# Row maxima taken over every fourth query, and the row written by a DMA from their own tile

## The chip, the core and the metric

The kernel runs on one core of a Trainium2 chip. The metric is the device time of one launch in microseconds (us). TensorE (PE in the views, PEld for its weight loads) multiplies; VectorE (DVE), ScalarE (ACT) and GpSimd (POOL) work on elements; SyncE (SP) issues the DMAs. Matmuls write PSUM, everything else lies in SBUF. About 0.2% is what a measurement of this kernel can tell from no change.

## The reference

Eight images of 512 channels by 1024 positions go through two attention layers.

```
xn   = group_norm(x, 32 groups)                      # layer 0
q, k, v = split(einsum('bchw,oc->bohw', xn, qkv_w))   # 8 heads of 64 channels
attn = softmax(einsum('bct,bcs->bts', q * scale, k * scale))
h    = einsum('bts,bcs->bct', attn, v)
x    = einsum('bchw,oc->bohw', h, proj_w) + proj_b + x
q = Wq x + bq ;  k = Wq x + bq ;  v = Wv x + bv       # layer 1, one head of 64 channels
x = gamma * (v . softmax(q . k)) + x
```

All is float32. The kernel splits each operand in a high part and a low rest (tiles with h and l in their names), and multiplies high by high, high by low and low by high.

## The kernel before

**One image.** A prologue makes the transposed values (`v`, 8 tiles of 128 positions) and q and k of heads 0 and 1 (`qk`). Then come 8 heads of 8 steps (h, j); a step handles 128 keys against 1024 queries. After head 7 a tail projects the heads to channels (`proj` for the first two pairs of heads, `out` for the last two), layer 1 makes its q and k (`g`) and values (`v1`), and 16 steps of layer 1 follow. Then the next image's prologue.

**One step on PE (L1215 to L1243).** In this order: the first half of a maximum tile (1 matmul, L1099), scores of the next step (4, L1115 and L1116), a first unit, the high part of exp(scores) times v (4, L1163 and L1164) with the second half of the maximum tile inside, the low part of the step before (2, L1174), a second unit. A unit is 3 matmuls, a quarter of one projection to q and k (`qk`), or of `proj`; `units` says which step takes which. A maximum tile is q (128 queries as weights) by k (512 keys): its row maximum is subtracted from the scores, as a 65th row of `q_lm` against a row of ones in `k_h1` (L1116). Maxima run 11 steps ahead (`MAX_AHEAD`), so that those of head h+1 are complete at step (h, 4).

**How the maxima become a row.** VectorE reduces each half tile (`row_max`, L822, or L820 where both halves lie in one pair), then both halves of all 8 tiles (`full_max`, L828) into `mx`, queries on partitions. PE transposes `mx` (L1111), ScalarE copies 8 rows of 128 with a sign change to `row` (L587), SP's DMA writes them into `q_lm` (L411). For heads 1 to 7 this stands in step (h-1, 5).

**PSUM.** Scores use `s0` and `s1` in turn, so scores of step j+1 wait until VectorE's `exp_lo` of step j-1 (L867) has emptied the bank. `acc` collects a head. `m0` takes q and k and the projections, and the transposes; `m1` takes both halves of each maximum tile in turn.

**VectorE in a step (L902 to L921).** First half's reduction, `exp_lo`, second half's reduction, and at j = 1 and 4 the low parts of k and q (`lo_qk`, L806 and L809). At j = 5 the order is: first half, `full_max`, second half, and only then `exp_lo`. Each engine runs its list in the order written.

**The tail.** At (7, 4) and (7, 5) VectorE divides head 7 by its denominators in pieces of 256 columns (L893, L894); pieces 2 and 3 follow the last product, with `add_out` (L927) between them. The bank of `out` (m, 1) for m = 0, 1 is that of (m, 0) and waits for `add_out`. In layer 1 the denominators lie in `s1`, where VectorE's reciprocal of the last ones (L1004) reads them; the next prologue's second `v` tile needs that bank.

Of the kernel before, what the change touches and what calls it, by code (L numbers as in the profile page):

```python
# [7 lines left out]
B, C, N = 8, 512, 1024  # L8
P = 128
KT = C // P  # L10
ST = N // P
HEADS = 8
# [25 lines left out]
    ("max", 0, 6), ("max", 0, 7), ("v", 6), ("row", 0), ("max", 1, 0), ("v", 7), ("max", 1, 1), ("max", 1, 2),  # L38
# [21 lines left out]
PIECES = tuple(slice(i * N // 4, (i + 1) * N // 4) for i in range(4))  # L60


def units(h, j):

    first = second = None
    if h + 2 < HEADS:
        first = {0: ("qk", h + 2, 0, 1), 1: ("qk", h + 2, 0, 3), 3: ("qk", h + 2, 1, 1), 4: ("qk", h + 2, 1, 3)}.get(j)
        second = {0: ("qk", h + 2, 0, 2), 2: ("qk", h + 2, 1, 0), 3: ("qk", h + 2, 1, 2)}.get(j)
    if j == ST - 1 and h + 3 < HEADS:
        second = ("qk", h + 3, 0, 0)  # L70
    if h in (4, 5):
        first = {6: ("proj", h - 4, 0, 1), 7: ("proj", h - 4, 1, 1)}.get(j, first)
        second = {5: ("proj", h - 4, 0, 0), 6: ("proj", h - 4, 1, 0)}.get(j, second)
    if h == 6 and 1 <= j <= 4:
        what = ("proj", 2 + (j - 1) // 2, (j - 1) % 2)
        first, second = (*what, 0), (*what, 1)
    return first, second
# [22 lines left out]
def place(what):  # L100
# [8 lines left out]
    if kind == "row":  # L109
        return "m1" if what[1] == 0 else "acc" if what[1] == HEADS else "m0"  # L110
# [5 lines left out]
def psum_uses():  # L116
# [10 lines left out]
    for what in PROLOGUE:  # L127
        add(what)
    add(("s", 0, 0))
    add(("qk", 2, 0))  # L130
    for h in range(HEADS):
        add(("pv", h))
        for j in range(ST):
# [4 lines left out]
            if j == 5 and h + 1 < HEADS:  # L138
                add(("row", h + 1))
# [6 lines left out]
    for what in LAYER1:  # L146
        if what[0] != "v1b":
            add(("v1", what[1]) if what[0] == "v1a" else what)
# [9 lines left out]
DVE_LINKS = 9  # L158
# [23 lines left out]
def set_of(p):  # L182

    return (0, 1, 2, 0)[p]


def attention_kernel(nc, x, wqk, wv, wv1, wp, wq1, pb, norm_w, norm_b, bv1, bq1, gamma, group, ident, out):
    with ExitStack() as ctx:
# [30 lines left out]
        w_p_0 = sb("w_p", [P, 2, C], F32R)  # L219
        w_qk = [sb(f"w_qk{i}", [P, 2, KT, P], F32R) for i in range(2)]  # L220
# [11 lines left out]
        row = sb("row", [ST, P], F32R)  # L232
        mx_half = [sb(f"mx_half{i}", [P, ST, NH]) for i in range(2)]
        mx = sb("mx", [P, P])
# [21 lines left out]
        tail_scaled, tail_hi, tail_lo = sem("tail_scaled"), sem("tail_hi"), sem("tail_lo")  # L256
        v_hi, mid_hi, mid_lo = sem("v_hi"), sem("mid_hi"), sem("mid_lo")
        wqk_loaded = [sem(f"wqk_loaded{i}") for i in range(2)]
        wv_loaded, wp_loaded = sem("wv_loaded"), sem("wp_loaded")
# [77 lines left out]
        def _(sp):  # L337
            sp.sem_inc(out_done, 16)
            sp.sem_inc(row_back, 16)
            sp.sem_inc(wv_loaded, 16)  # L340
# [49 lines left out]
            def load_wv(src):  # L390
                sp.dma_start(w_v[:].bitcast(F32), src.rearrange("p a (k n) -> p a k n", k=KT)).then_inc(wv_loaded, 16)
# [17 lines left out]
            def max_row(im, h):  # L409
                wait_drained(im, ("row", h))  # L410
                sp.dma_start(  # L411
                    q_lm[slot_of(h)][D : D + 1, :].rearrange("o (t p) -> o t p", p=P).bitcast(F32), row[:].bitcast(F32)
                ).then_inc(row_back, 16)

            def prologue(im):
# [6 lines left out]
                max_row(im, 0)  # L422
# [14 lines left out]
            def image(b, image_x, image_out, next_x):  # L437
                for h in range(HEADS):
# [3 lines left out]
                    if h < LAST:  # L442
                        max_row(b, h + 1)
# [14 lines left out]
                    if h == 6:  # L458
                        wait_filled(b, ("proj", KT - 1, 1))
                        load_wp(2)  # L460
                        load_wp(3)
                    if h == LAST:
                        load_wv(v1_hl)
                if next_x is not None:
                    wait_filled(b, ("out", KT - 1, 1))
                    sp.dma_start(x_in[:], next_x).then_inc(x_loaded, 16)
                    load_wp(0)
                    wait_filled(b, ("g", 1))
                    load_wqk(0)
                max_row(b, HEADS)  # L470
# [10 lines left out]
            load_wp(0)  # L481
# [9 lines left out]
        def _(pool):  # L491
# [3 lines left out]
            nc.gpsimd.memset(k_h1[0][:].bitcast(F32), 1.0)  # L495
            nc.gpsimd.memset(k_h1[1][:].bitcast(F32), 1.0).then_inc(ones_set, 1)
# [17 lines left out]
            def image(b, last):  # L514
# [32 lines left out]
        def _(act):  # L547
# [34 lines left out]
            def max_row(im, h):  # L582
                wait_filled(im, ("row", h))
                act.wait_ge(row_back, 16 + 16 * (im * (HEADS + 1) + h))
                pair = pair_of(("row", h))
                ps = bank["acc"][:, half(0)] if pair == "acc" else misc(pair)
                nc.scalar.activation(row[:], ps[0:ST, 0:P], ACT.Copy, scale=-1.0).then_inc(drained[pair], 1)  # L587

# [14 lines left out]
            def prologue(im, steps):  # L603
                for what in steps:
                    if what[0] == "v":
# [4 lines left out]
                    if what[0] == "row":  # L610
                        max_row(im, 0)
# [16 lines left out]
            def image(b, last):  # L628
# [10 lines left out]
                def tail_hi_piece(i):  # L639
# [5 lines left out]
                    nc.scalar.activation(hh[0][r, c], hf[r, c], ACT.Copy).then_inc(tail_hi, 1)  # L645

                for h in range(HEADS):
                    for j in range(ST):
                        i = h * ST + j
                        split = {1: (h + 2, 0), 4: (h + 2, 1)}.get(j) if h + 2 < HEADS else None  # L650
# [6 lines left out]
                        if j == 5 and h < LAST:  # L657
                            max_row(b, h + 1)
# [732 lines left out]
```

## Time and profile before

| what | value |
|---|---|
| time, median of 3 runs (lowest to highest) | 3035.84 us (3035.77 to 3036.43) |
| the profiled execution: its time, its span | 3036.74 us, 3035.0 us |
| granted TensorE clock, mean of the span | 0.998 of full speed |
| PE busy, PEld busy | 96%, 76% of the span |
| DVE, ACT, POOL busy | 70%, 57%, 14% |
| DMA engines busy | 18% |
| PE instructions | 12456 matmuls and as many weight loads |

The span is the part of the profiled execution that the trace covers; 1.7 us lie around it. A matmul's row in the timeline begins when it is issued and ends when its last result has left the array, so that the rows of a dense stream overlap. How far apart rows begin is what the stream costs. The time in square brackets at a row's end is how long the engine had no row before it, and who ended that.

### The profile page before, as it was taken

How to read it: one execution, taken by the hardware profiler on the slowest of the kernel's cores; microseconds unless marked ns; L12 is line 12 of the kernel's file. 1: busy time of each engine (PE TensorE's matmuls, PEld its weight loads, DVE VectorE, ACT ScalarE, POOL GpSimd, SP SyncE). 2: the span in 40 equal slices, each digit the busy share in tenths (PEclk: the TensorE clock that was granted, in tenths of full speed). 3: DMA queues.
4: the chain of work that ended last, by engine and by line, in shares of the span. 5: the costliest groups of instructions: out<-in, count | busy, mean ns of one | idle time of the engine just before them, and what ended most of it. 6: DMA issues, size and time to landing. Idle time of an engine off the chain costs nothing.

```text
span 3035.0 us, 32897 instructions
## 1 busy us (share of the span) xinstructions
PE 2919.6 (96%) x12456; PEld 2309.4 (76%) x12456; DVE 2126.0 (70%) x2815; ACT 1735.9 (57%) x2211; POOL 419.0 (14%) x245
## 2 busy tenths in 40 slices
PE   5999999999999999999999999999999999999998
PEld 4777777777777787777877778777787777777776
DVE  5777667776677766777667776677757777577773
ACT  3777437664377643776447764476535765357653
POOL 2011011120111101111101111011110111101111
PEclk9999999999999999999999999999999999999999
DMA  7111111111121111212112121121211212112010
GB/s 289 56 46 64 70 49 56 46 63 70 49 73 33 60 70 49 74 32 77 53 50 76 37 93 42 45 67 39 91 42 46 67 39 91 42 49 74 25 46 28
DMA packets 67405, 187.31 MB, mean 62 GB/s; under 512 B 22256, under 2 KB 23088, under 8 KB 64688
## 3 DMA queue, kind: packets, MB, share of 16 engines
q1 hardware_dynamic: 67248, 185.21, 18.3%
q8 instruction: 99, 1.62, 0.2%
q14 instruction: 58, 0.48, 0.1%
HBM read 138.81 MB, written 28.02 MB: 55 GB/s over the span
## 4 chain that ended last, share of the span: by engine, by line
PE 84%; DVE 9%; ACT 4%; issue 3%; DMA 1%; SPq 0%; POOL 0%; POOLq 0%; DVEq 0%; ACTq 0%
PE ps_s L1115 8%; PE ps_s L1116 8%; PE ps_misc L1099 7%; PE ps_acc L1163 7%; PE ps_acc L1164 6%; PE ps_acc L1174 6%; PE ps_misc L1049 6%; PE ps_misc L1051 5%; PE ps_misc L1050 5%; PE ps_s L1049 3%; PE ps_s L1051 3%; PE ps_s L1050 3%; PE ps_misc L1303 2%; PE ps_misc L1304 2%; PE ps_misc L1319 2%
## 5 line engine op out<-in xcount | busy, mean ns | idle before, releaser
L591 ACT ACTIVATE eh<-ps_s 128x1024 fp32r<-128x1024 f32 (+1 forms) x640 | 601.8, 940 | 686.5 <-PE ps_s L1116 682.9
L867 DVE TENSOR_TENSOR el<-ps_s,eh 128x1024 fp32r<-128x1024 f32 (+1 forms) x640 | 709.9, 1110 | 265.2 <-PE ps_acc L1319 160.9
L822 DVE TENSOR_REDUCE mx_half<-ps_misc 128x1 f32<-128x512 f32 x960 | 653.6, 686 | 331.2 <-PE ps_misc L1099 323.1
L594 ACT ACTIVATE ps_s<-ps_s 128x1024 f32<-128x1024 f32 (+1 forms) x640 | 596.1, 931 | 0.0
L1163 PE MATMUL ps_acc<-eh,vh 128*128 128x512 f32 x1024 | 404.8, 395 | 1.6 <-ACT hf L632 1.6
L1164 PE MATMUL ps_acc<-eh,vl 128*128 128x512 f32 x1024 | 401.5, 392 | 0.0
L1115 PE MATMUL ps_s<-q_hh,k_hl 128*128 128x512 f32 x896 | 358.4, 400 | 25.1 <-DVE el L867 25.1
L1116 PE MATMUL ps_s<-q_lm,k_h 65*128 65x512 f32 x896 | 355.3, 397 | 0.0
L1174 PE MATMUL ps_acc<-el,vh 128*128 128x512 f32 x1024 | 313.5, 396 | 0.0
L1099 PE MATMUL ps_misc<-k_hl,q_hh 128*128 128x512 f32 x704 | 274.5, 403 | 3.7 <-DVE mx_half L822 3.4
L569 ACT ACTIVATE vh<-ps_s 128x512 fp32r<-128x512 f32 x128 | 76.6, 598 | 335.7 <-PE ps_s L1051 335.7
L1049 PE MATMUL ps_misc<-xh,w_qk 128*128 128x512 f32 x576 | 228.8, 397 | 10.8 <-DVE xl L781 9.4
L1163 PEld LDWEIGHTS ps_acc<-eh,vh 128*128 128x128 f32 x1024 | 193.0, 188 | 48.0 <-ACT hf L632 8.3
L1051 PE MATMUL ps_misc<-xh,w_qk 128*128 128x512 f32 x576 | 226.5, 393 | 0.0
L1164 PEld LDWEIGHTS ps_acc<-eh,vl 128*128 128x128 f32 x1024 | 192.9, 188 | 43.8
L1050 PE MATMUL ps_misc<-xl,w_qk 128*128 128x512 f32 x576 | 225.6, 392 | 0.0
L1115 PEld LDWEIGHTS ps_s<-q_hh,k_hl 128*128 128x128 f32 x896 | 169.1, 189 | 71.5 <-DVE el L867 37.3
L1174 PEld LDWEIGHTS ps_acc<-el,vh 128*128 128x128 f32 x1024 | 188.0, 188 | 43.8
L1049 PE MATMUL ps_s<-w_v,xh 128*128 128x512 f32 x512 | 201.0, 392 | 1.9 <-DVE hf L1004 1.9
L1051 PE MATMUL ps_s<-w_v,xl 128*128 128x512 f32 x512 | 199.4, 389 | 0.0
L1050 PE MATMUL ps_s<-w_v,xh 128*128 128x512 f32 x512 | 199.4, 389 | 0.0
L1116 PEld LDWEIGHTS ps_s<-q_lm,k_h 65*128 65x128 f32 x896 | 169.5, 189 | 35.0
(160 smaller groups left out, 4618.8 us busy)
## 6 DMA issues: line engine op xcount, KB each, us to landing
w_qk<-qk_hl SPq DMA_DIRECT2D x70, 512.0 KB, 3.6
w_v<-v_hl SPq DMA_DIRECT2D x15, 2048.0 KB, 8.6
x_in<-in_x SPq DMA_DIRECT2D x8, 2048.0 KB, 8.3
x_mid<-in_x SPq DMA_DIRECT2D x8, 2048.0 KB, 10.6
out<-x_mid SPq DMA_DIRECT2D x16, 1024.0 KB, 4.3
k_h<-k_hl SPq DMA_DIRECT2D x48, 256.0 KB, 3.4
w_p<-p_hl SPq DMA_DIRECT2D x16, 512.0 KB, 4.1
x_r<-rden_row SPq DMA_DIRECT2D x32, 256.0 KB, 3.4
```

Source lines behind the costliest of these rows:

```text
L591: nc.scalar.activation(eh[i % 2][:, 0:width], src, ACT.Exp, scale=scale).then_inc(e_hi, 1)
L594: nc.scalar.activation(src, src, ACT.Exp, scale=scale).then_inc(e_full, 1)
L822: drain(nc.vector.reduce_max(mx_half[h % 2][:, t, n : n + 1], misc(pair), AX_X), what)
L867: nc.vector.tensor_tensor(el[i % 2][:, 0:width], src, eh[i % 2][:, 0:width].bitcast(F32), ALU.subtract).then_inc(emptied, 1)
L1049: nc.tensor.matmul(ps, w_high, m_high, start=start, stop=False)
L1050: nc.tensor.matmul(ps, w_high, m_low, start=False, stop=False)
L1051: return nc.tensor.matmul(ps, w_low, m_high, start=False, stop=stop)
L1115: nc.tensor.matmul(ps, k_hl[s][:, keys], q_hh[s][:, half(n)], start=True, stop=False)
L1116: return nc.tensor.matmul(ps, k_h1[h % 2][0 : D + 1, keys], q_lm[s][0 : D + 1, half(n)], start=False, stop=True)
L1163: nc.tensor.matmul(bank["acc"][:, half(n)], head_v(vh, h, key), moving, start=key == 0, stop=False)
L1164: last = nc.tensor.matmul(bank["acc"][:, half(n)], head_v(vl, h, key), moving, start=False, stop=False)
L1174: last = nc.tensor.matmul(bank["acc"][:, half(n)], head_v(vh, h, key), el[i % 2][:, half(a)], start=False, stop=key == ST - 1,)
```

## The change

The name of the change speaks of maxima, but the diff carries more, for it bundles what had been rearranged around them.

1. **Maxima.** A tile takes the queries t // 4 * 512 + t % 4 + 4 p, so its 128 weights lie 4 floats apart. `mx` is two tiles of 128 x 8; a row of 4 neighbours belongs to 4 neighbouring queries, and two DMAs per head write the row of half a head each, straight from `mx`. Transposes (9 an image), the copies to `row` and that tile are gone; `k_h1` holds -1. `full_max` runs in halves, at steps (h, 1) and (h, 5).

```diff
-                    last = nc.tensor.matmul(
-                        ps, q_hh[s][:, t * P : (t + 1) * P], k_hl[s][:, half(n)], start=True, stop=True
-                    )
+                    queries = slice(t // QT * HALF + t % QT, (t // QT + 1) * HALF, QT)
+                    last = nc.tensor.matmul(ps, q_hh[s][:, queries], k_hl[s][:, half(n)], start=True, stop=True)
...
-                fill(nc.tensor.transpose(ps[:, 0:P], mx[:], eye[:]), what)
...
-            def max_row(im, h):
-                wait_drained(im, ("row", h))
+            def max_row(im, h, n):
+
+                sp.wait_ge(max_ready, NH * (im * (HEADS + 1) + h) + n + 1)
                 sp.dma_start(
-                    q_lm[slot_of(h)][D : D + 1, :].rearrange("o (t p) -> o t p", p=P).bitcast(F32), row[:].bitcast(F32)
+                    q_lm[slot_of(h)][D : D + 1, half(n)].bitcast(F32), mx[h % 2][:, n * QT : (n + 1) * QT].bitcast(F32)
                 ).then_inc(row_back, 16)
```

2. **Steps.** Each step of heads 0 to 4 but the first has one unit (before: two in steps 0 and 3, none in 5 and 6). On VectorE, `exp_lo` of step 5 moves ahead of the second half's reduction; in step 1 the low part of q and the second half's reduction go ahead of `exp_lo`. The first pairs' projections move to steps (5, 6) and (6, 0) to (6, 4); two of the eight, (0, 1) and (1, 1), go to the tail.

```diff
-        first = {0: ("qk", h + 2, 0, 1), 1: ("qk", h + 2, 0, 3), 3: ("qk", h + 2, 1, 1), 4: ("qk", h + 2, 1, 3)}.get(j)
-        second = {0: ("qk", h + 2, 0, 2), 2: ("qk", h + 2, 1, 0), 3: ("qk", h + 2, 1, 2)}.get(j)
...
+        first = {0: ("qk", h + 2, 0, 3), 4: ("qk", h + 2, 1, 3)}.get(j)
+        second = {1: ("qk", h + 2, 1, 0), 2: ("qk", h + 2, 1, 1), 3: ("qk", h + 2, 1, 2)}.get(j)
+    if h + 3 < HEADS and j >= 5:
+        second = ("qk", h + 3, 0, j - 5)
```

VectorE, head 1 of the first image, steps 4 to 6 of the kernel before. `mx_half` is a half tile's maximum, `mx` the full one, `el` is `exp_lo`, the rows on `k_hl` and `q_lm` are the low parts:

```order
L867 TENSOR_TENSOR el<-ps_s,eh 128x1024 [waits pv_done,e_full]
L822 TENSOR_REDUCE mx_half<-ps_misc 128x1 [waits m1_filled]
L806 TENSOR_TENSOR k_hl<-ps_misc,k_hl 64x512 [waits k_hi]
L809 TENSOR_TENSOR q_lm<-ps_misc,q_hh 64x512 [waits q_hi]
L822 TENSOR_REDUCE mx_half<-ps_misc 128x1 [waits m1_filled]
L828 TENSOR_REDUCE mx<-mx_half 128x8 [waits m1_drained]
L822 TENSOR_REDUCE mx_half<-ps_misc 128x1 [waits m1_filled]
L867 TENSOR_TENSOR el<-ps_s,eh 128x1024 [waits pv_done,e_full]
```

The same place in the changed kernel:

```order
L896 TENSOR_TENSOR el<-ps_s,eh 128x1024 [waits pv_done,e_full]
L849 TENSOR_REDUCE mx_half<-ps_misc 128x1 [waits m1_filled]
L830 TENSOR_TENSOR k_hl<-ps_misc,k_hl 64x512 [waits k_hi]
L836 TENSOR_TENSOR q_lm<-ps_misc,q_hh 64x512 [waits q_hi]
L849 TENSOR_REDUCE mx_half<-ps_misc 128x1 [waits m1_filled]
L856 TENSOR_REDUCE mx<-mx_half 128x4 [waits m1_drained]
L896 TENSOR_TENSOR el<-ps_s,eh 128x1024 [waits pv_done,e_full]
```

The second reduction of step 5 now stands behind `el`. In step 1 it is the other way round in the changed kernel:

```order
L830 TENSOR_TENSOR k_hl<-ps_misc,k_hl 64x512 [waits k_hi]
L849 TENSOR_REDUCE mx_half<-ps_misc 128x1 [waits m1_filled]
L856 TENSOR_REDUCE mx<-mx_half 128x4 [waits m1_drained]
L836 TENSOR_TENSOR q_lm<-ps_misc,q_hh 64x512 [waits q_hi]
L849 TENSOR_REDUCE mx_half<-ps_misc 128x1 [waits m1_filled]
L896 TENSOR_TENSOR el<-ps_s,eh 128x1024 [waits pv_done,e_full]
```

There the low part of k was made in step 0, and `el` comes last.

3. **Tail.** Head 7's first 512 columns are divided in four pieces of 128, at (7, 4) to (7, 7). Between the products of the last step and the second half's last pair PE has other work (`TAIL`); the last piece's low part moves from POOL to VectorE. `w_p` of pairs 0 and 2 stays in SBUF; layer 1's value weights load in parts, the last quarter after (1, 1, 1).

```diff
+TAIL = (
+    (3, 0, 2), (2, 1, 2), (3, 1, 2), (0, 0, 3), (1, 0, 3), (2, 0, 3), (3, 0, 3),
+    (0, 1, 0), (0, 1, 1), (0, 1, 2), (1, 1, 0), (1, 1, 1), (1, 1, 2), (0, 1, 3), (1, 1, 3), (2, 1, 3), (3, 1, 3),
+)
...
+                        load_wv1(0)
+                        sp.wait_ge(wp1_read, b + 1)
+                        load_wv1(1)
```

4. **Layer 1 and prologue.** ScalarE copies the last denominators out of `s1` and VectorE inverts the copy. The prologue's last `v` tile is in halves (`va`, `vb`), and it ends with three units of q and k of head 2, not one. The last two maximum tiles of layer 1 stand earlier, and its first scores stand inside the last `v1` tile.

```diff
-    ("max", 0, 6), ("max", 0, 7), ("v", 6), ("row", 0), ("max", 1, 0), ("v", 7), ("max", 1, 1), ("max", 1, 2),
+    ("max", 0, 6), ("max", 0, 7), ("v", 6), ("max", 1, 0), ("va", 7), ("max", 1, 1), ("vb", 7), ("max", 1, 2),
...
-    ("max", HEADS, 3), ("v1a", 4), ("max", HEADS, 4), ("v1b", 4), ("max", HEADS, 5), ("v1a", 5), ("max", HEADS, 6),
-    ("v1b", 5), ("max", HEADS, 7), ("v1", 6), ("row", HEADS), ("v1", 7),
+    ("max", HEADS, 3), ("v1a", 4), ("max", HEADS, 4), ("v1b", 4), ("max", HEADS, 5), ("max", HEADS, 6), ("v1a", 5),
+    ("max", HEADS, 7), ("v1b", 5), ("v1a", 6), ("v1b", 6), ("v1a", 7), ("s1",), ("v1b", 7),
...
-                wait_filled(b, ("den", 1))
-                nc.vector.reciprocal(hf[:, half(1)], bank["s1"][:, half(0)]).then_inc(drained["s1"], 1)
                 dve.wait_ge(drained["s1"], use(b, ("den", 1), done=1))
+                link(nc.vector.reciprocal(hf[:, half(1)], hf[:, half(0)]))
```

## Rows read from the trace of the kernel before

**Rows 1.** The page: the chain that ended last, by engine

```profile
PE 84%; DVE 9%; ACT 4%; issue 3%; DMA 1%; SPq 0%; POOL 0%; POOLq 0%; DVEq 0%; ACTq 0%
```

**Rows 2.** Chain in order of time (start, us, what): last denominators of two images

```profile
1154.43 3.37 DVE hf L1004
1527.73 3.37 DVE hf L1004
```

**Rows 3.** Timeline of PE (start, us, what): a dense stretch, 24 matmuls apart

```profile
414.02 0.39 PE L1049 MATMUL ps_misc<-xh,w_qk 128*128 128x512 f32 x1
...
419.46 0.39 PE L1049 MATMUL ps_s<-w_v,xh 128*128 128x512 f32 x1
```

**Rows 4.** Timeline of PE: fourth image, head 1, steps 5 and 6

```profile
1245.71 0.47 PE L1099 MATMUL ps_misc<-k_hl,q_hh 128*128 128x512 f32 x1
...
1247.05 0.40 PE L1099 MATMUL ps_misc<-k_hl,q_hh 128*128 128x512 f32 x1
1248.09 0.50 PE L1115 MATMUL ps_s<-q_hh,k_hl 128*128 128x512 f32 x1 [0.64 <-DVE el L867]
1248.43 0.40 PE L1116 MATMUL ps_s<-q_lm,k_h 65*128 65x512 f32 x1
```

**Rows 5.** Timeline of DVE at the same place

```profile
1244.28 0.68 DVE L809 TENSOR_TENSOR q_lm<-ps_misc,q_hh 64x512 fp32r<-64x512 f32 x1
...
1245.49 0.15 DVE L828 TENSOR_REDUCE mx<-mx_half 128x8 f32<-128x16 f32 x1
1246.21 0.69 DVE L822 TENSOR_REDUCE mx_half<-ps_misc 128x1 f32<-128x512 f32 x1 [0.57 <-PE ps_misc L1099]
1246.82 1.22 DVE L867 TENSOR_TENSOR el<-ps_s,eh 128x1024 fp32r<-128x1024 f32 x1
1247.95 0.68 DVE L822 TENSOR_REDUCE mx_half<-ps_misc 128x1 f32<-128x512 f32 x1
```

**Rows 6.** Timeline of PE: stalls in heads 4 and 6

```profile
1335.60 0.50 PE L1049 MATMUL ps_misc<-hh,w_p 128*128 128x512 f32 x1 [0.82 <-ACT row L587]
...
1380.18 0.47 PE L1099 MATMUL ps_misc<-k_hl,q_hh 128*128 128x512 f32 x1 [0.42 <-DVE mx_half L822]
```

**Rows 7.** Timeline of PE: stalls in head 7 and in the tail

```profile
1419.74 0.50 PE L1115 MATMUL ps_s<-q_hh,k_hl 128*128 128x512 f32 x1 [1.23 <-DVE el L867]
...
1431.49 0.50 PE L1049 MATMUL ps_misc<-x_r,w_p 128*128 128x512 f32 x1 [1.24 <-DVE x_mid L927]
```

**Rows 8.** Timeline of DVE: the first piece of head 7

```profile
1416.22 1.75 DVE L893 RECIPROCAL hf<-ps_acc 64x256 f32<-64x256 f32 x1 [0.50 <-PE ps_acc L1174]
1418.00 0.43 DVE L894 TENSOR_TENSOR hf<-ps_acc,hf 64x256 f32<-64x256 f32 x1
```

**Rows 9.** Timeline of PE: stalls in a prologue and before layer 1's first step

```profile
1157.84 0.50 PE L1049 MATMUL ps_s<-w_v,xh 128*128 128x512 f32 x1 [0.27 <-DVE hf L1004]
...
1190.16 0.33 PE L1111 MATMUL ps_misc<-eye,mx 128*128 128x128 f32 x1 [0.39 <-DVE mx L828]
...
1195.71 0.50 PE L1049 MATMUL ps_misc<-xh,w_qk 128*128 128x512 f32 x1 [0.17 <-DVE mx_half L822]
...
1468.96 0.50 PE L1303 MATMUL ps_misc<-eh,vh 128*128 128x512 f32 x1 [0.44 <-DVE vl L800]
```

**Rows 10.** Groups of DVE by line: a reduction of both halves at once

```profile
L820 DVE TENSOR_REDUCE mx_half<-ps_acc 128x2 f32<-128x1024 f32 x96 | 116.4, 1213 | 0.0
```

**Rows 11.** Groups of PE by line: the transposes in `m0` and `m1`, 64 of 72

```profile
L1111 PE MATMUL ps_misc<-eye,mx 128*128 128x128 f32 x64 | 17.8, 279 | 3.1 <-DVE mx L828 3.1
```

**Rows 12.** Timeline of PEld: two loads behind matmuls of 4 columns

```profile
1482.30 0.19 PEld L1115 LDWEIGHTS ps_s<-q_hh,k_hl 128*128 128x128 f32 x1
1482.41 0.19 PEld L1116 LDWEIGHTS ps_s<-q_lm,k_h 65*128 65x128 f32 x1
```

**Rows 13.** DMA issues by line: KB each, median us to landing

```profile
den_c<-hf SPq DMA_DIRECT2D x56, 4.0 KB, 2.0
w_v<-p_hl SPq DMA_DIRECT2D x8, 512.0 KB, 5.3
```

More of the change, by code:

```diff
@@ L11 @@
 ST = N // P
+QT = ST // 2
 HEADS = 8
@@ L127, in psum_uses @@
     for what in PROLOGUE:
-        add(what)
+        if what[0] not in ("vb", "row"):
+            add(("v", what[1]) if what[0] == "va" else what)
     add(("s", 0, 0))
@@ L146, in psum_uses @@
     for what in LAYER1:
-        if what[0] != "v1b":
+        if what[0] not in ("v1b", "s1"):
             add(("v1", what[1]) if what[0] == "v1a" else what)
@@ L157 @@
 START_LINKS = 5
-DVE_LINKS = 9
+DVE_LINKS = 12
 def pair_of(what):
@@ L231, in attention_kernel @@
         ones = sb("ones", [P, P], F32R)
-        row = sb("row", [ST, P], F32R)
         mx_half = [sb(f"mx_half{i}", [P, ST, NH]) for i in range(2)]
-        mx = sb("mx", [P, P])
+        mx = [sb(f"mx{i}", [P, ST], F32R) for i in range(2)]
         cols = sb("cols", [P, 5, KT])
@@ L421, in prologue @@
                 twin(im, 1)
-                max_row(im, 0)
+                for n in range(NH):
+                    max_row(im, 0, n)
             def spread_denominators(b, h):
@@ L442, in image @@
                     if h < LAST:
-                        max_row(b, h + 1)
+                        for n in range(NH):
+                            max_row(b, h + 1, n)
                     if h + 4 <= HEADS:
@@ L687, in split_g, with exp1_high @@
                     last_part.then_inc(g_hi, 1)
+                def exp1_high(i):
+                    act.wait_ge(t1_filled, b * NH * ST + i + 1)
+                    exp_high(b, HEADS * ST + i, bank["s0"][:, half(i % 2)], HALF, 1.0)
                 for what in LAYER1:
@@ L693, in image @@
                         split_v(b, what[1], 1)
-                    if what[0] == "row":
-                        max_row(b, HEADS)
+                    if what[0] == "s1":
+                        exp1_high(0)
                 def copy_outputs():
@@ L717, in image @@
                             norm_hi_part(b + 1, k)
+                wait_filled(b, ("den", 1))
+                nc.scalar.activation(hf[:, half(0)], bank["s1"][:, half(0)], ACT.Copy).then_inc(drained["s1"], 1)
             for b in range(B):
@@ L876, in add_proj @@
                     wait_filled(b, what)
-                    if m == 0 and n == 0:
+                    if what == PROJECT_AT[5, 6]:
                         dve.wait_ge(mid_loaded, 16 * (b + 1))
@@ L900, in image @@
                         maximum = max_of(h, j)
-                        if h == 6 and 2 <= j <= 5:
-                            add_proj(2 + (j - 2) // 2, (j - 2) % 2)
+                        before = divmod(h * ST + j - 1, ST)
+                        if before in PROJECT_AT:
+                            add_proj(*PROJECT_AT[before][1:])
                         if maximum:
                             row_max(b, *maximum, only=0)
-                        if j == 5 and h < LAST:
-                            full_max(b, h + 1)
-                        if j == 5 and maximum:
+                        if j in (1, 5) and h < LAST:
+                            full_max(b, h + 1, j // 4)
+                        if j == 1 and h + 2 < HEADS:
+                            lo_q(b, h + 2, 0)
                             row_max(b, *maximum, only=1)
@@ L960, in image @@
                         row_max(b, *what[1:])
-                        if what[2] == ST - 1:
-                            full_max(b, HEADS)
+                        if what[2] % QT == QT - 1:
+                            full_max(b, HEADS, what[2] // QT)
                 def out_of(m):
@@ L1143, in prologue @@
                         project_v(im, what[1], 0)
+                    if what[0] == "va":
+                        project_v(im, what[1], 0, range(KT // 2))
+                    if what[0] == "vb":
+                        project_v(im, what[1], 0, range(KT // 2, KT))
                     if what[0] == "qk":
@@ L1148, in prologue @@
                         max_part(im, *what[1:])
-                    if what[0] == "row":
-                        max_row(im, 0)
                 head_scores(im, 0, 0)
-                qk_part(im, 2, 0, 0)
+                for k in range(KT - 1):
+                    qk_part(im, 2, 0, k)
             def image(b, last_image):
@@ L1262, in project_g, with scores1 @@
                     fill(last, what)
+                def scores1(i):
+                    n, j = divmod(i, ST)
+                    if i == 0:
+                        pe.wait_ge(row_back, 16 * NH * (b + 1) * (HEADS + 1))
+                        wait_drained(b, ("v1", ST - 2))
+                    pe.wait_ge(t1_drained, 1 + b * NH * ST + max(i - 1, 0))
+                    scores(HEADS, bank["s0"][:, half(i % 2)], slice(j * P, (j + 1) * P), n).then_inc(t1_filled, 1)
                 for what in LAYER1:
@@ L1274, in image @@
                         max_part(b, *what[1:])
-                    if what[0] == "row":
-                        max_row(b, HEADS)
-                def scores1(i):
-                    n, j = divmod(i, ST)
-                    if i == 0:
-                        pe.wait_ge(row_back, 16 + 16 * (b + 1) * (HEADS + 1))
-                        wait_drained(b, ("v1", ST - 2))
-                    pe.wait_ge(t1_drained, 1 + b * NH * ST + max(i - 1, 0))
-                    scores(HEADS, bank["s0"][:, half(i % 2)], slice(j * P, (j + 1) * P), n).then_inc(t1_filled, 1)
+                    if what[0] == "s1":
+                        scores1(0)
                 den = bank["s1"][:, half(0)]
```

224 lines of the change are left out of this document (116 added, 108 removed).

## The prediction

> **What bounds the kernel now.** I read the page first: the chain that ended last is PE for 84% [rows 1], with the clock at its higher level (2.4 GHz) nearly throughout. So the time is PE's list, and the question is how far its rows lie apart. In a dense stretch 24 matmuls take 419.46 - 414.02 = 5.44 us [rows 3], 0.2267 us each. The code gives 1544 matmuls of 512 columns an image: 96 for v, 192 for q and k, 128 + 16 for maxima, 256 for scores, 384 for the heads' products, 96 to project, 24 for g, 96 for v1, 32 + 224 in layer 1. That is 350.0 us. An image takes 1527.73 - 1154.43 = 373.3 us [rows 2]: 23.3 us are lost in each, 186 us in all. The change removes no matmul but 9 short transposes an image, so all it can win lies in these 23.3 us.
>
> The timeline of PE shows where they go. A row lasts some 0.40 us and the next would begin after 0.227, so a bracket says 0.17 us less than was lost: at 1248.09 the row begins 1.04 us after the one before, 0.81 lost, with 0.64 in the bracket [rows 4]. Behind each stall the next row is late too (1248.43, 0.34 after, 0.11 lost), since a load of weights that waited is not hidden: two loads that nothing covers lie 0.11 us apart [rows 12]. A stall thus costs its bracket + 0.28. Rows without a bracket carry the rest, mostly a few hundredths each, and I leave those as they are.
>
> **The change part by part**, each sum for one image.
>
> *Heads 0 to 3.* The stall at 1248.09 (0.92 with its tail) waits for `el`. Why `el` is late stands in VectorE's rows: `full_max` ends at 1245.64, then VectorE idles 0.57 us until the second half's matmul of 1245.71 is there, reduces it (0.61 to the next row), and only then starts `el` at 1246.82 [rows 4, 5]. The queue order makes the stall: a wait for PE stands ahead of what PE waits for. With the small gaps around the transpose (0.07 at 1245.71, and three more) I count 1.3 us a head. The change puts `el` first in step 5, and gives the step three matmuls more, 0.68 us of cover. But it builds the same order into step 1: the second half's matmul is the 8th there, so its result is with VectorE some 7 x 0.227 + 0.50 = 2.1 us into the step (0.50 from rows 4 and 5: 1245.71 to 1246.21); reduction 0.61 and `el` 1.22 end at 3.9. A step is now 15 matmuls, 3.4 us, and its second matmul, the score that needs this `el`, stands at 3.6. So 0.35 with the uncovered load is lost there. Step 0 is now the short one (13 matmuls): its second half, the 9th matmul, is reduced at about 1.82 + 0.50 + 0.69 = 3.0 us, where the next maximum is due at 2.95 and needs its weights 0.11 ahead: 0.15 to 0.2. Step 4 has both low parts on VectorE: `el` 1.13, two reductions 1.22 and 2 x 0.61 (1244.28 to the next row; its own 0.68 at most) make 3.6 against 3.4, and step 5 with 2.5 takes it back. What is left is about 0.55 a head; 0.75 is won, 3.0 in four heads.
>
> *Heads 4 to 6.* At 1335.60 the projection waits 0.82 + 0.28 = 1.10 for `m0`, which the transpose and its copy hold [rows 6]; with the small ones the head loses 1.65 and will lose 0.55: 1.1 won. In head 5 step 5 gets no unit (12 matmuls), VectorE is still behind from step 4, and the next maximum is some 0.7 late; I count 0.4 won. In head 6 the 0.42 + 0.28 at 1380.18 gets a unit as cover and VectorE's `add_proj` (0.75) fits in steps of 16 to 18 matmuls (3.6 to 4.1): 0.8 won. Together 2.3.
>
> *Head 7 and the tail.* At 1419.74 PE waits 1.23 + 0.28 = 1.51 for an `el` behind a piece of 1.75 + 0.43 [rows 7, 8]. Pieces half as wide cost about 1.1; with `el` that is 2.3, and the steps are 10 to 13 matmuls, 2.3 to 2.9. I leave 0.1: 1.4 won. In the tail the 1.24 + 0.28 at 1431.49 waits for `add_out` of `out` (0, 0) behind a piece. In the new list 9 x 3 matmuls that need neither stand ahead: `out` (0, 1) comes 21 matmuls (4.8 us) after the last product, the piece (2.2) and `add_out` end at about 3.9. The last pair's product of the second half stands at 8.8, its operand is ready at about 7.5. 1.5 won. The new cover has one thin place: the last quarter of layer 1's values is fetched after (1, 1, 1), 36 matmuls or 8.2 us on, and needed at 63 matmuls, 14.3. A load of that size has landed in 5.3 us [rows 13], so it arrives at about 13.9. Cover 0.4; if it is gone, it costs what the load is late, on PE directly.
>
> *Prologue.* The 0.27 + 0.28 at 1157.84 waits for the reciprocal of 3.37 in `s1` [rows 2, 9]; ScalarE's copy frees the bank after about 0.6, in time: 0.55 won in 7 of 8 images. VectorE's scaling behind it comes 0.6 later; the bank next wanted then has 0.9 left. The transpose's wait (0.39 + 0.17, and 0.14 around it) goes: 0.7. The wait of 0.17 + 0.28 at 1195.71 goes, since half a tile of v now stands behind the maximum that it waits for: 0.45.
>
> *Layer 1.* The 0.44 + 0.28 at 1468.96 goes, as the exponential gets 6 matmuls as cover. But maxima 5 and 7 now lie 10 matmuls (2.3 us) apart in the one `acc`; the reduction of 1.21 [rows 10] begins about 1.44 after the first: 0.5 lost. The first scores need a value tile's bank some 0.3 early. 0.1 worse.
>
> *Transposes and the row.* 64 + 8 transposes [rows 11] cost PE little by themselves; their gaps are counted above. The row now takes two DMAs of 128 pieces of 16 bytes. Nearest is the spreading of denominators, 128 pieces of 32 bytes, 2.0 us [rows 13]. The row is wanted two steps after `full_max`, some 6 us, in a prologue 3.5, and the copy and the wait for it are saved, so it costs nothing; a blocked SP would cost the excess, behind it stand only loads wanted a head later.
>
> *Weights 4 floats apart.* 144 loads an image, 1152 in all, read this way. The trace has no such read. Uncovered, a packed load takes 0.11 us [rows 12], and a matmul covers 0.227. So bounds: at no extra time nothing is lost; a load four times as long, 0.44, would add 0.21 to each, 243 us. A gain is excluded, since covered loads are free already. I take nothing lost in the stream, the row being half of what covers it, and keep a few microseconds for loads that wait. The Trainium skill, Advanced Engine Details and Errata, section SBUF Cachelines, says that a reader needs at least two hits on a line of 16 bytes to hide the memory's latency; here each weight has a line of its own. The page gives no figure; with the load at half its rate, an estimate from the page, 0.22 would still fit under a matmul and the sum stands, and no run shown so far tells.
>
> **The sum.** 3.0 + 2.3 + 1.4 + 1.5 + 0.55 + 0.7 + 0.45 - 0.1 = 9.8 an image, 78.4 in eight, less 0.55 for the denominators' wait that the last image never had and less 0.6 for the copy that now stands in its end: 77.2. The profiled execution took 3036.7, so 2959.5; the median lies 0.9 lower: 2959.
>
> **The rivals.**
> - *VectorE only moves the wait.* Steps 1, 4 and 5 keep VectorE as full as before, and the order built into step 1 is the one that costs most now. If heads win nothing (3.0 + 2.3 fall away), 4.5 an image are left: 3036 - 35 = 3001. For it: VectorE's sum in step 4 is over the step's. Against: step 5 had an idle 0.57, and the units are now even.
> - *Spaced weights are slow.* From 0.227 us a load on, each adds what is above, 1152 times; the 77 us are used up at 0.227 + 0.067 = 0.29, 2.7 times a packed load. At four times, 0.44: 2959 + 243 = 3202. Slower. For it: nothing in the trace; the page above is a reason. Against: the margin of two.
> - *Spaced weights cost only where the load waits.* At twice, 0.11 more at some 20 places an image where a maximum waits for its bank: 18 us, 2977.
> - *The change doesn't do what it says*: every wait taken away is followed by another that ended just behind it (a row that lands late, a quarter of the weights that lands late), and the time stays: 3035.
> - *More than I count*: the small gaps (3 us an image) shrink as well: 2935.
>
> **How the numbers follow.** Forecast 0.56, spread 2940 to 2985; third rival 0.10, inside it; first rival 0.16; the fifth 0.06; weights slow 0.09; nothing changed 0.03. The range goes from 2932 to 3006, which leaves out the slow weights, the unchanged time and the forecast's outer ends, 0.16 to 0.2. Within 0.2%, what a measurement can tell, is 3030 to 3042. Faster 0.88, same 0.03, slower 0.09.
>
> **What would show it.** Right: the period between two images near 363.5 us; no row L1111; PE's row of step 6 without a bracket, one of about 0.2 at step 2 on `el`; the tail from head 7's last product to `g` without a bracket; the next image's second v tile at once. The weights: the rows behind a maximum's load lie 0.23 apart as everywhere; at 0.3 and more the second rival is right. The first is right if brackets on `el` or `mx_half` in heads add up as before. Wrong altogether if PE waits for a DMA, the row or the last quarter of the values.

## The result

The changed kernel takes 2989.6 us (median; 2988.5 to 2992.5), the kernel before 3035.8: a ratio of 0.985, interval 0.9833 to 0.9867. That is 46 us faster where 77 were forecast: the right sign, inside the range, and 30 us short of the forecast. The kernel before was measured anew beside each set of runs, at 3035.1 to 3036.5 us, so times of two sets can differ by about 1 us without a cause in the kernel.

The page of the changed kernel, the chain that ended last, by engine (against [rows 1]):

```profile
PE 92%; DVE 4%; issue 2%; ACT 1%; DMA 1%; POOL 0%; SPq 0%; POOLq 0%; DVEq 0%; ACTq 0%
```

The largest waits of PE in the kernel before, without those of the start (what waited, for what: us in total, times, longest):

```profile
PE ps_s L1115 <- DVE el L867: 30.2, 40, 1.3
PE ps_misc L1049 <- ACT row L587: 12.3, 16, 0.8
PE ps_misc L1049 <- DVE x_mid L927: 9.9, 8, 1.2
PE ps_misc L1303 <- DVE vl L800: 3.4, 8, 0.4
PE ps_misc L1099 <- DVE mx_half L822: 3.4, 8, 0.4
PE ps_misc L1111 <- DVE mx L828: 3.1, 8, 0.4
PE ps_s L1049 <- DVE hf L1004: 1.9, 7, 0.3
```

The same view of the changed kernel:

```profile
PE ps_acc L1140 <- DVE mx_half L847: 1.7, 7, 0.2
PE ps_misc L1089 <- issue: 1.7, 8, 0.2
PE ps_acc L1197 <- ACT hf L653: 1.5, 8, 0.2
PE ps_misc L1140 <- DVE mx_half L849: 1.4, 8, 0.2
PE ps_acc L1197 <- ACT eh L614: 1.3, 2, 0.6
```

Every bracket that the prediction aimed at is gone: for `el`, the row, `x_mid`, `vl`, `mx`, `hf`. The brackets, the smaller ones of before too, shrink from some 69 us to under 8. By the prediction's own rule, a bracket plus 0.28, that would be far more than 46 us. So what is lost now stands in rows without a bracket. Head 1 of the fourth image, steps 0 to 2 and step 5 (timeline of PE: start, us, what; every row of L1140 is a maximum, also where the view names its operand `w_v`):

```profile
1211.27 0.39 PE L1198 MATMUL ps_acc<-eh,vl 128*128 128x512 f32 x1
1211.63 0.59 PE L1140 MATMUL ps_misc<-w_v 128*128 128x512 f32 x1
1212.05 0.39 PE L1146 MATMUL ps_s<-q_hh,k_hl 128*128 128x512 f32 x1
...
1215.31 0.40 PE L1140 MATMUL ps_misc<-w_v 128*128 128x512 f32 x1
1215.76 0.50 PE L1146 MATMUL ps_s<-q_hh,k_hl 128*128 128x512 f32 x1
1216.10 0.40 PE L1147 MATMUL ps_s<-q_lm,k_h 65*128 65x512 f32 x1
...
1227.49 0.40 PE L1198 MATMUL ps_acc<-eh,vl 128*128 128x512 f32 x1
1227.81 0.60 PE L1140 MATMUL ps_misc<-k_hl,q_hh 128*128 128x512 f32 x1
1228.24 0.40 PE L1197 MATMUL ps_acc<-eh,vh 128*128 128x512 f32 x1
```

At 1211.63 and 1227.81 a maximum has waited 0.13 and 0.08 us for its bank. Its own row then lasts 0.59 and 0.60 instead of 0.40, and the next row begins 0.42 and 0.43 after it, 0.20 late. The view draws no bracket, because the rows overlap. At 1215.76 the score is 0.45 behind the row before it and the next 0.34: 0.23 + 0.11 lost for `el`, as the prediction had it (0.35).

Loss by stage of one image: the length between two rows of PE, less its matmuls (in 512 columns) times 0.2267 us. The stages begin, in the kernel before, at 1154.69, 1198.61, 1315.32, 1405.71, 1436.40, 1468.96 and end at 1527.99, with 182.25, 481, 370.75, 120, 140.25 and 252.03 matmuls; in the changed kernel at 1137.77, 1181.76, 1297.12, 1381.86, 1412.79, 1445.91 to 1504.83, with 188, 480, 352, 132, 140 and 252.03. The last column is the kernel of the second experiment.

| stage | forecast to win | loss before | loss after | won | loss, every second query |
|---|---|---|---|---|---|
| prologue | 1.7 | 2.60 | 1.37 | 1.23 | 1.05 |
| heads 0 to 3 | 3.0 | 7.66 | 6.54 | 1.12 | 5.04 |
| heads 4 to 6 | 2.3 | 6.34 | 4.94 | 1.40 | 4.30 |
| head 7 and tail | 2.9 | 3.49 | 1.01 | 2.48 | 1.00 |
| `g`, `v1`, maxima | -0.1 | 0.77 | 1.38 | -0.61 | 1.14 |
| steps of layer 1 | 0 | 1.89 | 1.79 | 0.10 | 1.79 |
| sum | 9.8 | 22.75 | 17.03 | 5.72 | 14.32 |

The transposes' own 2.25 matmuls (0.51 us) come on top: an image takes 367.06 where it took 373.30.

### The profile page after: what moved, and what is told of

It reads as the page before. It is cut to its first block, busy times and chain, and to the rows that moved or that the text cites. A ratio compares the mean times of both kernels' runs of the same rounds, so it can differ in the third digit from the quotient of the medians.

```text
span 2988.5 us, 32824 instructions
## 1 busy us (share of the span) xinstructions
PE 2929.6 (98%) x12384; PEld 2377.6 (80%) x12384; DVE 2122.8 (71%) x2910; ACT 1730.4 (58%) x2163; POOL 416.8 (14%) x253
## 4 chain that ended last, share of the span: by engine, by line
PE 92%; DVE 4%; issue 2%; ACT 1%; DMA 1%; POOL 0%; SPq 0%; POOLq 0%; DVEq 0%; ACTq 0%
PE ps_s L1146 9%; PE ps_s L1147 9%; PE ps_misc L1140 8%; PE ps_acc L1197 7%; PE ps_acc L1198 7%; PE ps_acc L1208 7%; PE ps_misc L1089 6%; PE ps_misc L1091 6%; PE ps_misc L1090 5%; PE ps_s L1090 4%; PE ps_s L1089 4%; PE ps_s L1091 4%; DVE el L896 2%; PE ps_misc L1342 2%; PE ps_misc L1343 2%; PE ps_misc L1358 2%
## 5 line engine op out<-in xcount | busy, mean ns | idle before, releaser
L1140 PE MATMUL ps_misc<-k_hl,q_hh 128*128 128x512 f32 x704 | 286.6, 420 | 1.4 <-DVE mx_half L849 1.4
L1140 PEld LDWEIGHTS ps_misc<-k_hl,q_hh 128*128 128x128 f32 x704 | 213.3, 309 | 52.8 <-issue 21.9
```

Of the source, the lines that this page charges most:

```text
L1140: last = nc.tensor.matmul(ps, q_hh[s][:, queries], k_hl[s][:, half(n)], start=True, stop=True)
```

## The experiments

**1. Packed weights.** Each tile takes 128 neighbours again; the order of all else is the changed kernel's.

```diff
-queries = slice(t // QT * HALF + t % QT, (t // QT + 1) * HALF, QT)
+queries = slice(t * P, (t + 1) * P)
...
+for t in range(n * QT, (n + 1) * QT):
+    sp.dma_start(q_lm[...][D : D + 1, t * P : (t + 1) * P], mx[h % 2][:, t : t + 1])
```

> The changed kernel, but a maximum tile takes 128 neighbouring queries again, so its weights lie packed; the row is then written by one DMA per tile (128 pieces of 4 bytes, 8 DMAs a head instead of 2). Everything else stays. Theory W (a load of spaced weights takes longer, and shows where the maximum waited for its bank): in the changed kernel 16 places an image lose 0.20 to 0.24 us behind a maximum that waited, against 0.08 to 0.11 with packed weights in the kernel before; 16 x 0.12 = 1.9 an image, and up to 1 more if the few thousandths behind every maximum go too: 2.0 to 2.9 an image, 16 to 23 us, so 2967 to 2974. The mean load of a maximum's weights falls from 0.31 to about 0.19 us. Theory O (the missing 30 us are VectorE's order and the turns of the bank, whatever the weights): no change, 2986 to 2993. If the eight DMAs make the row late, PE waits for a DMA at a head's first scores and the time rises.

Measured: 2971.7 us, 18 less than the changed kernel. Theory W holds, theory O falls. The eight DMAs may cost something too: in the prologue the first scores come 0.35 us late, which the next run does not show; the bracket there names no cause.

**2. Every second query.**

```diff
-queries = slice(t // QT * HALF + t % QT, (t // QT + 1) * HALF, QT)
+queries = slice(t // 2 * 2 * P + t % 2, (t // 2 + 1) * 2 * P, 2)
```

> The changed kernel, but a maximum tile takes every second query of 256, so its weights lie 2 floats apart, two of them in 16 bytes; the row is written by 4 DMAs a head (128 pieces of 8 bytes each). Theory W by lines of 16 bytes (the rule of the Trainium skill, Advanced Engine Details and Errata, section SBUF Cachelines: two hits on a line are enough): the load takes what a packed one takes, 0.19 us, and the time is that of the packed run. Theory W by distance: something between, a load of about 0.23 to 0.27 us and half of the packed run's gain. Rival: any distance costs the same, load 0.31 us, time 2986 to 2993.

Measured: 2968.9 us, 20.7 less than the changed kernel. The groups of weight loads by line (count, then busy us and mean ns of one, then idle before), of the kernel before, the changed one, the packed one and this one:

```profile
L1099 PEld LDWEIGHTS ps_misc<-k_hl,q_hh 128*128 128x128 f32 x704 | 131.9, 187 | 60.0 <-DVE mx_half L822 17.9 <-issue 16.5
```

```profile
L1140 PEld LDWEIGHTS ps_misc<-k_hl,q_hh 128*128 128x128 f32 x704 | 213.3, 309 | 52.8 <-issue 21.9 <-DVE mx_half L849 7.4
```

```profile
L1141 PEld LDWEIGHTS ps_misc<-k_hl,q_hh 128*128 128x128 f32 x704 | 132.2, 188 | 58.8 <-issue 21.4 <-DVE mx_half L850 10.5
```

```profile
L1141 PEld LDWEIGHTS ps_misc<-k_hl,q_hh 128*128 128x128 f32 x704 | 137.0, 195 | 56.9 <-issue 20.7 <-DVE mx_half L850 10.2
```

A load takes 188 ns packed, 195 with weights 2 floats apart, 309 with 4. The reading by distance is out: nearly the whole price comes between 2 and 4. The rule of the Trainium skill (Advanced Engine Details and Errata, section SBUF Cachelines: two hits on a line of 16 bytes are enough) agrees with these three numbers; no run here tells two neighbours from two in one line. In the stream the same place as at 1227.81 (timeline of PE, this kernel):

```profile
1218.09 0.40 PE L1199 MATMUL ps_acc<-eh,vl 128*128 128x512 f32 x1
1218.38 0.48 PE L1141 MATMUL ps_misc<-k_hl,q_hh 128*128 128x512 f32 x1
1218.70 0.40 PE L1198 MATMUL ps_acc<-eh,vh 128*128 128x512 f32 x1
```

The wait is much the same (0.06, there 0.08), the row lasts 0.48, the next is 0.32 behind: 0.09 late instead of 0.20. Sixteen such places an image at 0.11 make 1.8 of the 2.7 us by which the two sums of the table differ; most of the rest lies in thousandths around maxima that did not wait: directly behind them nothing is lost, but such a maximum itself begins some 0.004 to 0.016 later than in this run, with no row that stands out.

**3. The maxima's part alone, on the old order.** The kernel before with tiles of every fourth query, the row by two DMAs, no transpose, no copy.

```diff
-fill(nc.tensor.transpose(ps[:, 0:P], mx[:], eye[:]), what)
...
+for n in range(NH):
+    sp.dma_start(q_lm[...][D : D + 1, half(n)], mx[h % 2][:, n * QT : (n + 1) * QT])
```

> The kernel before with the maxima's part of the change alone: every fourth query, two tiles of maxima, the row written by two DMAs, no transpose and no copy; units, VectorE's order, tail, denominators and layer 1 as before. By the terms of the prediction this part carries the prologue's 0.7, the waits for the bank that the transpose holds in heads 4 and 5 (about 2) and small gaps, some 3 an image, less the spaced weights' price of 0.1 at 8 places and up to 1 in the stream: 1.2 to 3 an image, so 3012 to 3026. Theory that the rest of the diff carries most of the 46 us: this one stays above 3010. Rival (the row without a transpose is the gain): 2995 or less. If spaced weights cost more than the transposes did: over 3036.

Measured: 3039.1 us (ratio 1.0009, interval 1.0000 to 1.0019), where I had expected 3012 to 3026. What the change is named for wins nothing by itself; it rather costs 3 us. Its head 1, steps 5 and 6 (timeline of PE, as [rows 4]):

```profile
1246.72 0.60 PE L1081 MATMUL ps_misc<-k_hl,q_hh 128*128 128x512 f32 x1
1247.16 0.39 PE L1135 MATMUL ps_acc<-eh,vh 128*128 128x512 f32 x1
...
1248.10 0.62 PE L1081 MATMUL ps_misc<-k_hl,q_hh 128*128 128x512 f32 x1
1249.23 0.50 PE L1089 MATMUL ps_s<-q_hh,k_hl 128*128 128x512 f32 x1 [0.51 <-DVE el L849]
```

The score is 1.13 behind the row before it, where [rows 4] has 1.04: a little more lost, though the bracket is shorter, 0.51 for 0.64. Heads 0 to 3 lose 9.31 us here, 7.66 in the kernel before. Where the transpose stood in the kernel before (timeline of PE), and what VectorE waits for here (timeline of DVE):

```profile
1246.47 0.27 PE L1111 MATMUL ps_misc<-eye,mx 128*128 128x128 f32 x1
```

```profile
1247.36 0.69 DVE L804 TENSOR_REDUCE mx_half<-ps_misc 128x1 f32<-128x512 f32 x1 [0.70 <-PE ps_misc L1081]
```

What sets the pace there is the chain from the second half's matmul over its reduction and `el` to the score: 1245.71 to 1248.09 in the kernel before, 2.38 us [rows 4], 1246.72 to 1249.23 here, 2.51. The transpose stood beside this chain, so without it the score comes no sooner; and the spaced load, by which VectorE gets the half 0.14 later (0.64 after its matmul began, 0.50 before), makes the chain longer. Heads 4 to 6 lose 5.61 instead of 6.34, the prologue 2.34 instead of 2.60: the waits that a transpose caused are gone, and loads of 0.31 us stand in their place.

**4. The order of step 5 alone, in the kernel before.**

```diff
-if j == 5 and maximum:
-    row_max(b, *maximum, only=1)
 head_exp_lo(h, j)
...
-if j != 5 and maximum:
+if maximum:
     row_max(b, *maximum, only=1)
```

> The kernel before with one edit: in step 5 exp_lo goes ahead of the second half's reduction on VectorE, as in the changed kernel; no unit is added there. If the order alone made the stall of 0.92 behind el, five heads win it: 5 x 0.92 x 8 = 37 us, 2999. If the wait only moves: el ends about 1246.9 instead of 1247.95 in head 1, the second reduction about 1247.5 instead of 1246.8, and the next step's maximum, due at 1247.05 less what is won, waits for its bank instead; 0.3 to 0.4 a head is left, 12 to 16 us, 3020 to 3024. If nothing is won, 3036.

Measured: 3032.0 us (ratio 0.9985, interval 0.9976 to 0.9995): 4 us won, not 12 to 16 and far from 37. Head 1, first maximum of steps 6 and 7 (timeline of PE):

```profile
1245.18 0.50 PE L1097 MATMUL ps_misc<-k_hl,q_hh 128*128 128x512 f32 x1 [0.21 <-DVE mx_half L822]
1245.52 0.39 PE L1113 MATMUL ps_s<-q_hh,k_hl 128*128 128x512 f32 x1
...
1248.43 0.50 PE L1097 MATMUL ps_misc<-k_hl,q_hh 128*128 128x512 f32 x1 [0.22 <-DVE mx_half L822]
1248.77 0.40 PE L1113 MATMUL ps_s<-w_v 128*128 128x512 f32 x1
```

The one wait of 0.64 has become two of 0.21 and 0.22, each with its uncovered load. By the starts that is 0.49 twice for 0.92 once, so here nothing is won: heads 0 to 3 of this image lose 7.74 us, 7.66 in the kernel before. The 4 us come from other images (7.03 for 7.63 in the third). Order without more cover moves the wait. The changed kernel, which puts a unit into steps 5 and 6 as well, shows no such wait there; units without the new order were not run.

**5. The maxima's part alone, every second query.** As 3, with the slice of 2 and four DMAs a head.

> The kernel before with the row written by DMAs and no transpose, as in the run with the maxima's part alone, but a maximum tile takes every second query (4 DMAs a head). That run came out at 3039 with every fourth query, 3 us over the kernel before. Theory W: there the transposes' removal won about 30 us and the spaced weights took them back (behind its maxima the stream loses 71.7 us over the run where the kernel before loses 42.9, ahead of them 24.3 against 19.6: 33 us); with weights 2 floats apart most of that returns, 3006 to 3016. Rival: the transposes were never worth anything in this order of steps, and the 3 us are noise of the row's DMAs: 3034 to 3040.

Measured: 3035.1 us (ratio 0.9999, interval 0.9990 to 1.0008), 4 less than run 3 where I had expected 23 to 33. My expectation was wrong, and the rival's reason is not the whole of it: new waits took what was won. Layer 1's first scores in this kernel (timeline of PE), and the queue of SP at that place:

```profile
1467.03 0.50 PE L1089 MATMUL ps_s<-q_hh,k_hl 128*128 128x512 f32 x1 [0.73 <-DMA q_lm<-mx]
```

```profile
1463.18 2.43 SPq L407 DMA_DIRECT2D q_lm<-mx  x4
```

Four issues take SP 2.43 us, and the scores come 0.89 late for the row (the bracket has 0.73 of it); in the prologue and at head 7's first scores 0.29 each is lost, where run 3 loses nothing; no bracket names the cause there, and the row is what is left. With the loads behind them these are 1.8 us an image, less 0.2 and 0.35 which they give back at the next wait (0.26 in the bracket before layer 1's first products, 0.48 in run 3; the prologue's last wait, 0.31 + 0.11 there, is 0.07 here): some 10 us that run 3 does not have. Without them run 5 would stand near 3025, an estimate: the spaced weights would cost 14 us in the old order and the missing transposes win 11. A projection in head 4 that waits for POOL's `x_r` here and not in run 3 (1.3 us of brackets in eight images) is not in this sum. No run shows the weights and the transposes apart there.

**6. `exp_lo` first in step 1** (with every second query).

```diff
 lo_q(b, h + 2, 0)
-row_max(b, *maximum, only=1)
 head_exp_lo(h, j)
...
-if maximum and not (j == 1 and h + 2 < HEADS):
+if maximum:
     row_max(b, *maximum, only=1)
```

> The changed kernel with every second query (2968.9), and on VectorE in step 1 exp_lo goes ahead of the second half's reduction, so that the scores of step 2 no longer wait 0.24 + 0.11 for el. Theory that the order only moves the wait (the prediction's first rival, confined to this step): the second half is reduced some 1.1 later, the next step's first maximum finds its bank taken and waits about 0.3 + 0.1; time 2964 to 2974. Theory that the wait is the price of the order that was built in: five heads win 0.35 each, 14 us, 2955.

Measured: 2969.4 us, against 2968.9. In head 1 the first maximum of step 2 now comes 0.50 behind the row before it, 0.27 late, with 0.12 behind it; the score that waited for `el` does not wait. The wait has moved by one row and kept its size. The prediction's first rival is right about this step, but no larger than this step.

**7. Four waits mended by order alone** (with every second query).

```diff
-for what in steps:
+for what in maxima_first(steps, (("qk", 1, 0), ("qk", 1, 1))):
...
+for m in (2, 3): add_out(m, 0)
+mid_lo_part(0, 0); mid_lo_part(1, 0)
+add_out(0, 1)
+mid_lo_part(2, 0); mid_lo_part(3, 0)
...
-    ("max", HEADS, 7), ("v1b", 5), ("v1a", 6), ("v1b", 6), ("v1a", 7), ("s1",), ("v1b", 7),
+    ("max", HEADS, 7), ("v1b", 5), ("v1a", 6), ("v1b", 6), ("v1a", 7), ("v1c", 7), ("s1",), ("v1d", 7),
+DVE_LAYER1 = maxima_first(LAYER1, (("v1b", 4),))
```

> The changed kernel with every second query (2968.9), and four waits taken away by order alone: VectorE reduces the prologue's maxima (0, 1) and (0, 3) ahead of the low parts of head 1's q and k (0.33 and 0.39 an image there); it adds out (0, 1) ahead of the last two low parts of the first half, so that g finds its bank free (0.44); it reduces layer 1's maximum 5 ahead of the split of value tile 4 (0.53); layer 1's first scores stand 3 matmuls later (0.35). If each wait was the last one in its place: 2.0 an image, 16 us, 2953. If others end just behind them: 2960 and more. A row of layer 1 that lands later than its scores would show as a wait for a DMA.

Measured: 2951.3 us, 17.6 less than run 2. First the places in the changed kernel (timeline of PE: `g`, maximum 7, layer 1's first scores), then the same three here:

```profile
1412.79 0.47 PE L1089 MATMUL ps_misc<-xh,w_qk 128*128 128x512 f32 x1 [0.21 <-issue]
...
1437.11 0.85 PE L1140 MATMUL ps_acc<-k_hl,q_hh 128*128 128x512 f32 x2 [0.24 <-DVE mx_half L847]
...
1443.53 0.47 PE L1146 MATMUL ps_s<-q_hh,k_hl 128*128 128x512 f32 x1
```

```profile
1394.79 0.39 PE L1110 MATMUL ps_s<-k_hl,q_lm 128*128 128x512 f32 x1
1395.01 0.39 PE L1108 MATMUL ps_misc<-xh,w_qk 128*128 128x512 f32 x1
...
1418.74 0.63 PE L1159 MATMUL ps_acc<-k_hl,q_hh 128*128 128x512 f32 x2
...
1425.10 0.39 PE L1110 MATMUL ps_s<-w_v,xl 128*128 128x512 f32 x1
1425.33 0.39 PE L1165 MATMUL ps_s<-q_hh,k_hl 128*128 128x512 f32 x1
```

`g` and the scores follow 0.22 and 0.23 behind the row before them, where they followed 0.59 and 0.49; the two rows of the maximum take 0.63 together where they took 0.85. The fourth place is the prologue, which now loses 0.35 us and lost 1.05 in run 2. The prologue, head 7 with the tail, and layer 1 up to its steps win 2.0 us an image together, what the four waits were put at: nothing waited behind them.

**8. Step 1 shortened** (on top of 7).

```diff
 nc.tensor.matmul(bank["acc"][:, half(n)], head_v(vh, h, key), moving, ...)
+if inside:
+    max_part(b, *inside, only=1)
...
-if j in (1, 5) and h < LAST:
-    full_max(b, h + 1, j // 4)
+if j == 5 and h < LAST:
+    full_max(b, h + 1, 1)
...
+if j == 2 and h < LAST:
+    full_max(b, h + 1, 0)
```

> The kernel with the four waits mended (2951.3), and two edits in step 1 of heads 0 to 5: PE takes the second half of the maximum one matmul earlier (inside the first pair of products, not behind it), and VectorE takes the maximum over four tiles in step 2 and not ahead of the low part of q. There VectorE idles 0.19 us for that half and the four tiles cost 0.07, ahead of the reduction that el stands behind; the scores of step 2 wait 0.26 + 0.11 for el in five heads. Theory that the wait is the length of VectorE's list in step 1: the wait falls by 0.23, and with it some of the uncovered load; 0.23 to 0.35 a head, 9 to 14 us, 2937 to 2942. Theory that the list only moves (as with exp_lo put first): the second half waits for its bank instead, 2948 to 2955.

Measured: 2940.9 us, 10.4 less than run 7; against the kernel before a ratio of 0.9686, interval 0.9672 to 0.9699. It is the fastest version here. The place of 1215.76 in this kernel (timeline of PE):

```profile
1195.46 0.40 PE L1161 MATMUL ps_misc<-w_v 128*128 128x512 f32 x1
1195.69 0.48 PE L1167 MATMUL ps_s<-q_hh,k_hl 128*128 128x512 f32 x1
1196.01 0.39 PE L1168 MATMUL ps_s<-q_lm,k_h 65*128 65x512 f32 x1
```

The score no longer waits (0.23 behind the maximum, 0.49 in run 7); 0.09 behind it is left. So 0.26 us of that wait were what stood ahead of `el` on VectorE in step 1: the maximum over four tiles, and the 0.19 that it idled for the second half. The two edits were not run apart.

## Why the prediction was right and where it was wrong

Run times side by side:

| weights of a maximum | order of before | order of the change |
|---|---|---|
| packed | 3035.8 (transposes) | 2971.7 (8 DMAs a head) |
| every second | 3035.1 | 2968.9 |
| every fourth | 3039.1 | 2989.6 |

**The failed step is "Weights 4 floats apart".** It took nothing lost in the stream and "a few microseconds for loads that wait", which no term of the sum holds. It cost 20.7 us (2989.6 less 2968.9). The first half of the reasoning held in the main: the load takes 1.6 times a packed one (309 ns for 188), not the twice that the prediction estimated, the rows directly behind maxima that did not wait lie 0.23 apart, and the slow end of 3202 was far off; the thousandths around them still make some 0.9 us an image. The second was mis-sized: the third rival had named this mechanism, at twice a packed load and 20 places an image, 18 us and 2977. Sixteen places, with 0.20 to 0.24 lost behind each for 0.08 to 0.12, are that rival. By the prediction's own sign, 0.3 and more behind a maximum, the second rival would be right; but the rows show 0.42 only behind maxima that had waited. The third rival should have been part of the forecast, since the prediction itself left a maximum that waits in every head.

**Heads 0 to 3**, 0.75 forecast for each, 0.28 measured, and 0.66 with close weights ((7.66 - 5.04) / 4). So the term was right up to 0.1, given fast loads. Of its pieces: the `el` of step 2 cost 0.34 (0.35 forecast); the maximum of step 1 cost 0.13 + 0.20 (0.15 to 0.2 forecast); the one in step 5, 0.08 + 0.20, had been left to "step 5 takes it back".

**Heads 4 to 6**, 2.3 forecast, 1.40 measured, 2.04 with close weights. The late maximum in head 5 costs 0.35 + 0.23 (0.7 forecast).

**Head 7 and tail**, 2.9 forecast, 2.48 measured. Both stalls of [rows 7] are gone. What I had not followed is the row behind the tail: `g` takes the bank of `out` (0, 1), which VectorE adds only behind four low parts; at 1412.79 that loses 0.37 + 0.08. Run 7 gets it back. The last quarter of layer 1's values, the "one thin place", shows in no wait.

**Prologue**, 1.7 forecast, 1.23 measured. The waits for the denominators, the transpose and the last maximum [rows 9] are gone; the second `v` tile follows at once:

```profile
1140.27 0.39 PE L1091 MATMUL ps_s<-w_v,xl 128*128 128x512 f32 x1
1140.50 0.39 PE L1089 MATMUL ps_s<-w_v,xh 128*128 128x512 f32 x1
```

Two maxima that wait for `acc` there cost 0.93 instead of 0.74 before; they are part of the weights' price.

**Layer 1**, -0.1 forecast, -0.51 measured. Maximum 7 loses 0.40 + 0.24 (0.5 forecast), the first scores 0.26 + 0.08 (0.3 forecast), and the 0.72 of before is gone, as forecast; hundredths make the rest, the 0.08 behind `g` among them.

**The transposes** were put at nothing by themselves. In the changed kernel their 0.51 us an image, 4 us in eight, were won, and no term held them; in the old order, runs 3 and 5, nothing came of it.

**The rivals.** That VectorE only moves the wait is true of an order that is changed alone (runs 4 and 6), and wrong for the change, which gives steps 5 and 6, the ones without a unit, three matmuls of cover each: heads 0 to 6 won 2.5 of the 5.3 forecast, not zero. By its time, 3001, it lay about as near to the result as the third rival did; by its mechanism it was the lesser part. With every second query the order of the change wins 66 us, and 2968.9 is 10 from the forecast: 5.3 - 4.66 in the heads, 0.4 in `g`, 0.15 in the prologue and 0.2 in layer 1, 1.4 us an image or 11 us, less 4 for the transposes, and 2 to 3 more for the late row of denominators that the last section tells of.

## What to carry to other kernels

A bracket in the timeline is what a wait left uncovered before the row; a slow weight load behind a wait shows only in the row's own length and in the start of the next, so sums are made from starts. An order of elements that is chosen for one reader (here the DMA that writes the row) is paid for by another (here the load of weights): look at how far apart that reader's elements lie, and where it has no cover. Where a chain through another engine sets the pace, work taken off the waiting engine wins nothing and a new order moves the wait; shorten that chain, or put cover ahead of its result.

## What had not been expected of the hardware

The price of spaced weights does not grow evenly with the distance: 188, 195 and 309 ns a load for 1, 2 and 4 floats. And one small DMA varies more than its median of 1.4 us tells. The changed kernel's chain in order of time, at head 6's denominators in the fifth image:

```profile
1752.19 3.48 DMA rden_row<-rden_c
1755.68 3.80 DMA q_hh<-rden_row
1759.62 2.40 POOL hf L549
```

```profile
1762.04 1.06 ACT L658 ACTIVATE k_hl<-hf 64x1024 fp32r<-64x1024 f32 x1 [1.94 <-POOL hf L549]
```

In the fourth image the second of these two DMAs was issued 2.2 us after the first, here 3.5. ScalarE's copy of that head (the row on ACT) then holds up its next exponential, and PE waits 0.6 for `eh`. Two images of eight have this row and take 368.5 us; the others take 367.1 to 367.3, as far as their length can be read, and the first, whose prologue is in another order, 369.1. Beside it the trace shows one thing: of the 56 such pairs in the changed kernel the second DMA follows more than 3 us after the first in five, and in each of these five a packet of 16 KB on an instruction queue (q8) begins 1.0 to 1.5 us after the first was issued; in none of the others does one begin before the first has landed. In runs 1 and 2 four pairs with such a packet 1.2 us after the first take 1.4 all the same, so that the packet is the cause no run shows.
